# Two of the four stores of turned attention weights issued by ScalarE instead of SyncE

## The chip, the cores and the metric

The kernel runs on one core of a Trainium2 chip. The metric is the device time of one execution in microseconds (us), lower is better. The engines named here are TensorE (PE in the profile, its weight loads PEld), VectorE (DVE), ScalarE (ACT), GpSimd (POOL) and SyncE (SP). SyncE does no arithmetic; it issues transfers. A row whose engine reads SPq or ACTq is the issue of a transfer on that engine's queue.

## The reference

One Perceiver layer on 8 batches of 64 latent tokens of 512 values, in float32, with a context of 1601 rows of 512 values per batch: a cross attention, a self attention of 16 heads, and a mixture of 8 experts of which each token takes 2. The change lies in the cross attention:

```
q = (x @ Wq + bq)                      # 16 heads of 32
k, v = (ctx @ Wkv + bkv)               # 1601 rows each
attn = softmax(einsum('bhnd,bhkd->bhnk', q * SCALE, k))
out  = einsum('bhnk,bhkd->bhnd', attn, v)
```

The softmax is left unnormalised until the end: the kernel needs P, the exponentials of the scores less their row's maximum, with the 1601 rows of the context along the contraction for the second product. The scores come out with the tokens on the partitions, so P has to be turned.

## The kernel before, in words

**Precision.** Products are made from a high and a low part of each float32 operand. ScalarE writes the high part (it rounds), VectorE or GpSimd subtracts it from the original and so writes the low part.

**Tiling.** The 16 heads make 8 pairs; 2 heads of 64 tokens fill 128 partitions. The 1601 rows of the context are cut into chunk 0 (7 tiles of 128) and chunk 1 (6 tiles, 705 rows). So a batch has 16 passes, called pairs here: `g` = 0 to 7 in chunk 0, 8 to 15 in chunk 1. A loop over the first 7 batches (`batch(b)`, written once for each engine) runs 19 steps each: step `g` starts pair `g` where `g` < 16, and TensorE makes the outputs of pair `g` - 3. The last batch (`unit`) turns P on TensorE and is not touched by the change.

**One step, engine by engine.** Each engine executes its own list in the order written; semaphores tie them together.
- TensorE: scores of pair `g` into one of two buffers in PSUM (L1057), then the step's one or two pieces of K and V of the next chunk (L165 to L167, three banks in turn), then the outputs of pair `g` - 3 (L1069).
- VectorE: the negated maximum of the scores (L876), the sum of the two halves of the outputs of pair `g` - 4 (L869), in some steps two turnings of context (L722), then the turning of P, `Pe` to `Tt`, within 32x32 blocks (L889), and last the low parts of the step's pieces (L739 for K, L745 for V).
- ScalarE: the exponential of pair `g` into `Pe` (L692), the high part of the P that has come back turned, of pair `g` - 2 (L699), the high parts of the step's pieces (L585 for K, two instructions a piece; L589 for V), and context (L575).
- GpSimd: the low part of P (L552) and of the context (L536).
- SyncE: `store_groups` writes `Tt` to device memory in four transfers, one for each group of 32 partitions (L417), which moves the blocks to their places; `load_groups` reads it back as `PTr` once all four have landed (L425). Between the two stand the loads of the next context, of the queries, or the stores of outputs.

**What waits for what.** `Tt` exists once: VectorE turns P of pair `g` only when all four stores of pair `g` - 1 have landed. `Pe` exists once too: ScalarE's exponential of pair `g` waits for the turning of pair `g` - 1. VectorE's low part of a piece waits for ScalarE's high part of it. The stores wait for the turning of their pair, and for the load of two pairs before, which frees the place in device memory.

The pieces by step are set by `SLOTS_TURNED`: steps 0 to 7 hold K384 twice, K384 twice, V, V twice, K322 twice, K322, K322 and V, V twice; steps 8 to 15 hold K512, K512 twice, K512, V, V, V twice, K384, K384; steps 16 to 18 hold K384 twice, V, V twice. The number after K is the columns of the context in the piece.

Of the kernel before, what the change touches and what calls it, by code (L numbers as in the profile page):

```python
# [19 lines left out]
def f32(ap):  # L20

    return ap.bitcast(F32)


def perceiver_kernel(nc, x_in, ctx_in, Wq, bq, Wkv, bkv, Wproj, bproj,
# [9 lines left out]
    NP = NH // 2  # L35
# [27 lines left out]
    GROUPS = P // BLOCK  # L63
# [6 lines left out]
    p_dram = [nc.dram_tensor(f"p_groups{i}", [P, 4, 7 * 32], F32, kind="Internal").ap() for i in range(2)]  # L70
# [3 lines left out]
    with ExitStack() as whole:  # L74
        sems = {}

        def sem(name):
            if name not in sems:
                sems[name] = whole.enter_context(nc.semaphore(name))
            return sems[name]  # L80
# [282 lines left out]
        def program(block):  # L363
            def load_blocks(sp, b, c, s, groups=range(GROUPS)):

                t0, _ = SUBS[c][s]
                valid, _ = sub_cols(c, s)
                full = valid // BLOCK
                src = ctx_in[bass.ds(b, 1), :, :].rearrange("a k d -> (a k) d")
                of_group = src[t0 * P:t0 * P + full * BLOCK, :].rearrange("(n j) (g c) -> g j n c", j=BLOCK, g=GROUPS)  # L370
                for g in groups:
                    sp.dma_start(raw[s][g * BLOCK:(g + 1) * BLOCK, 0:full, :], of_group[g]) \
                        .then_inc(sem(f"raw_in{s}"), 16)
                if full * BLOCK < valid and GROUPS - 1 in groups:
                    assert valid == full * BLOCK + 1 and t0 * P + valid == CK
                    sp.dma_start(raw[s][0:P:BLOCK, full, :], src[CK - 1, :].rearrange("(g c) -> g c", g=GROUPS)) \
                        .then_inc(sem(f"raw_in{s}"), 16)
# [7 lines left out]
            def load_wkv(eng, half, groups):  # L385
                cols = slice(D * half, D * half + D)
                for g in groups:
                    eng.dma_start(Wkv_raw[g * BLOCK:(g + 1) * BLOCK, :, cols], wkv[g][:, :, cols]) \
                        .then_inc(sem(f"wkv_in{half}"), 16)
# [18 lines left out]
                        sp.dma_start(f32(dst[r0:r0 + HD, pairs, S * h:S * (h + 1)]),  # L408
                                     src[h][:, pairs, bass.ds(b * S, S)]).then_inc(sem(f"q_in{half}"), 16)

            def store_groups(sp, n, m):

                cols = BLOCK * CHUNK[m // NP][1]
                sp.wait_ge(sem("p_turned"), n + 2)
                sp.wait_ge(sem("p_loaded"), 16 * n + 1)
                for g in range(GROUPS):
                    sp.dma_start(p_dram[m % 2].rearrange("(q j) g e -> g j q e", q=GROUPS)[g][:, :, 0:cols],  # L417
                                 Tt[g * BLOCK:(g + 1) * BLOCK, :, 0:cols]).then_inc(sem("p_stored"), 16)

            def load_groups(sp, n, m):  # L420
# [14 lines left out]
            @block.sync  # L435
            def _(sp):
                load_blocks(sp, 0, 0, 0, (0, 1))
                load_wkv(sp, 0, (0, 1))
                sp.dma_start(bkc[:, :], bkv[0:D].rearrange("(j r) -> r j", r=64), allow_slow_non_contiguous=True).then_inc(sem("bk_in"), 16)
                load_wkv(sp, 1, range(GROUPS))  # L440
                sp.dma_start(x_tok[:, :, :], x_rows).then_inc(sem("x_in"), 16)
                sp.dma_start(Wq_raw[:, :, :], Wq.rearrange("(k p) n -> p k n", p=P)).then_inc(sem("wq_in"), 16)
                sp.dma_start(bqc[:, :], bq.rearrange("(m p) -> p m", p=P), allow_slow_non_contiguous=True).then_inc(sem("bq_in"), 16)
                sp.wait_ge(sem("ctx_turned"), KC)
                load_blocks(sp, 0, 0, 1)
                sp.wait_ge(sem("ctx_turned"), 2 * KC)
                load_blocks(sp, 0, 1, 0)

                sp.wait_ge(sem("q_split"), KC)
                sp.dma_start(q_dram[0].rearrange("(m p) t -> p m t", p=P), f32(q_hi[:, :, :])).then_inc(sem("q_out"), 16)  # L450
                sp.dma_start(q_dram[1].rearrange("(m p) t -> p m t", p=P), f32(q_lo[:, :, :])).then_inc(sem("q_out"), 16)
                sp.wait_ge(sem("q_out"), 32)
                sp.wait_ge(sem("zeroed"), 2)
                load_queries(sp, 0, 0)
                load_queries(sp, 0, 1)
                sp.wait_ge(sem("ctx_turned"), 3 * KC)
                load_blocks(sp, 0, 1, 1)
                sp.sem_inc(sem("u_free"), 1)
                sp.sem_inc(sem("p_stored"), 1)
                sp.sem_inc(sem("p_loaded"), 17)  # L460

                def batch(b):
                    n0 = pairs_before(b, 0)
                    for g in range(2 * NP + LAG):
                        if g < 2 * NP:
                            store_groups(sp, n0 + g, g)
                        if g == 1:
                            sp.wait_ge(sem("ctx_turned"), ctx_before(b, 0) + KC)
                            load_blocks(sp, b + 1, 0, 0, (0, 1))
                        elif g == 2:  # L470
                            load_blocks(sp, b + 1, 0, 0, (2, 3))
                        elif g == 5:
                            sp.wait_ge(sem("ctx_turned"), ctx_before(b, 1))
                            load_blocks(sp, b + 1, 0, 1, (0, 1))
                        elif g == 6:
                            load_blocks(sp, b + 1, 0, 1, (2, 3))
                        elif g == NP + 2:
                            store_outputs(sp, b, 0)
                        elif g == NP + 3:
                            sp.wait_ge(sem("ctx_turned"), ctx_before(b, 1) + KC)  # L480
                            load_blocks(sp, b + 1, 1, 0, (0, 1))
                        elif g == NP + 4:
                            load_blocks(sp, b + 1, 1, 0, (2, 3))
                        elif g == NP + 5:
                            sp.wait_ge(sem("s_made"), n0 + NP + 4)
                            load_query_part(sp, b + 1, 0, 0)
                        elif g == NP + 6:
                            load_query_part(sp, b + 1, 0, 1)
                        elif g == NP + 7:
                            sp.wait_ge(sem("ctx_turned"), ctx_before(b + 1, 0))  # L490
                            load_blocks(sp, b + 1, 1, 1, (0, 1))
                        if g < 2 * NP:
                            load_groups(sp, n0 + g, g)
                    load_blocks(sp, b + 1, 1, 1, (2, 3))
                    sp.wait_ge(sem("s_made"), n0 + 2 * NP)
                    load_query_part(sp, b + 1, 1, 0)
                    load_query_part(sp, b + 1, 1, 1)
                    store_outputs(sp, b, 1)

                with sp.Fori(0, BE) as b:  # L500
                    batch(b)
                sync_seam(sp)
                sync_heads(sp)
                sync_experts(sp)
# [63 lines left out]
            def _(act):  # L568
# [116 lines left out]
                def batch(b):  # L685
                    n0, kv0 = pairs_before(b, 0), kv_before(b, 0)
                    for g in range(2 * NP + LAG):
                        if g < 2 * NP:
                            c, i = g // NP, g % NP
                            act.wait_ge(sem("s_max"), n0 + g + 1)  # L690
                            act.wait_ge(sem("p_turned"), n0 + g + 1)
                            nc.scalar.activation(Pe[:, 0:VALID[c]], S_cols(c, 0, VALID[c], g % 2), ACT.Exp,  # L692
                                                 bias=stat[:, 0, c, i:i + 1], accum_out=stat[:, 1, c, i:i + 1]) \
                                .then_inc(sem("p_exp"), 1)
                        if 2 <= g < 2 * NP + 2:
                            m = g - 2
                            cols = BLOCK * CHUNK[m // NP][1]
                            act.wait_ge(sem("p_loaded"), 16 * (n0 + m) + 33)
                            nc.scalar.copy(PTb[m % 2][:, 0, :, 0:cols], PTr[m % 2][:, :, 0:cols]).then_inc(sem("p_hi"), 1)  # L699
                        for r in range(FIRST_PIECE[g], FIRST_PIECE[g + 1]):  # L700
                            kv_hi(kv0 + r, loop_kv_bank(r), *piece_at(r))
                        for c, i in blocks_at(g):
                            _, cc, s, k = unit_ctx(b, c, i)
                            blocks_hi(ctx_before(b, c) + i, cc, s, k)
# [1781 lines left out]
```

## Time and profile before

| | us |
|---|---|
| median of 3 runs (lowest, highest) | 1338.29 (1332.0, 1344.08) |
| the profiled execution, its own time | 1336.22 |
| span of that execution, first to last instruction | 1334.5 |
| PE busy | 1221.9 (92%) |
| DVE busy | 921.6 (69%) |
| ACT busy | 747.8 (56%) |
| POOL busy | 467.7 (35%) |

The span is what the instructions cover; the execution's own time is 1.7 us longer. Busy time is an average over stages with different limits, and matmuls are pipelined with modelled ends, so a PE that reads 92% is not at its peak. The issue of a transfer is not counted as busy time. What bounds a stage is read from the waits and from the order of time in it.

### The profile page before, as it was taken

Reading aid. Unit: us, or ns where it says so; the run is one execution under the profiler, and the core shown is the slowest. Engines: PE = TensorE matmul, PEld = TensorE weight load, DVE = VectorE, ACT = ScalarE, POOL = GpSimd, SP = SyncE. Lnnn points to the kernel's source line nnn. Section 1 sums busy time; section 2 is a strip of 40 time slices with the busy share of each in tenths; the row PEclk is TensorE's granted clock in tenths of the full one; section 3 lists DMA queues with packets and bytes.
Section 4 is the critical chain, followed back from the end, with each engine's and each line's share of the span. In section 5 each row is a group of like instructions: output and inputs, shape, how many; then the busy total and the mean of one; then the engine's idle time right before and its main releaser. Section 6 shows DMA issues by size and latency. Waiting matters only on the chain.

```text
span 1334.5 us, 20649 instructions
## 1 busy us (share of the span) xinstructions
PE 1221.9 (92%) x6397; PEld 1048.2 (79%) x6398; DVE 921.6 (69%) x1333; ACT 747.8 (56%) x1170; POOL 467.7 (35%) x335
## 2 busy tenths in 40 slices
PE   7899899989989999889989998987999899999998
PEld 5687787778778789778778777976787688888886
DVE  5567767667668657676676766777589836488885
ACT  5455556556556556555655655654323626588772
POOL 3324535435444443453443544264533210000002
PEclk9999999999999999899999999998999999999999
DMA  7356657657566575566665765593347458399993
GB/s 181 87 140 182 173 125 198 173 139 202 162 160 179 156 189 144 158 183 146 183 175 129 206 167 138 100 202 55 72 168 278 146 198 267 113 339 343 358 330 103
DMA packets 268774, 238.57 MB, mean 179 GB/s; under 512 B 74880, under 2 KB 215584, under 8 KB 268720
## 3 DMA queue, kind: packets, MB, share of 16 engines
q1 hardware_dynamic: 266112, 232.84, 61.8%
q0 software_dynamic: 1280, 4.20, 0.9%
q10 hardware_dynamic: 1344, 1.05, 0.3%
q8 instruction: 21, 0.34, 0.1%
q14 instruction: 17, 0.14, 0.0%
HBM read 170.42 MB, written 67.60 MB: 178 GB/s over the span
## 4 chain that ended last, share of the span: by engine, by line
PE 44%; DVE 21%; DMA 12%; issue 10%; SPq 7%; ACT 5%; DVEq 0%; ACTq 0%; POOL 0%
DMA p_groups<-Tt 9%; DVE Ks L739 6%; SPq L417 5%; PE ps_turn L165 4%; PE ps_turn L166 4%; PE ps_turn L167 4%; DVE stat L876 4%; DVE Tt L889 3%; PE ps_out L2419 3%; PE ps_out L2421 3%; PE ps_out L2420 3%; PE ps_scores L2395 3%; PE ps_scores L2393 3%; PE ps_scores L2394 2%; ACT Ks L585 2%
## 5 line engine op out<-in xcount | busy, mean ns | idle before, releaser
L552 POOL TENSOR_TENSOR PTb<-PTr,PTb 128x896 fp32r<-128x896 f32 (+1 forms) x112 | 222.4, 1986 | 302.3 <-ACT PTb L699 302.3
L692 ACT ACTIVATE Pe<-ps_scores,stat 128x896 f32<-128x896 f32 (+1 forms) x112 | 104.2, 931 | 214.7 <-DVE stat L876 214.7
L889 DVE STREAM_TRANSPOSE Tt<-Pe 128x896 f32<-128x896 f32 (+1 forms) x112 | 116.4, 1039 | 140.0 <-DMA p_groups<-Tt 123.2
L536 POOL TENSOR_TENSOR cT_lo<-cT_raw,cT_hi 128x384 fp32r<-128x384 f32 (+2 forms) x124 | 125.8, 1034 | 163.9 <-ACT cT_hi L575 163.9
L1069 PE MATMUL ps_out<-PTb,Vs 128*128 128x256 f32 x728 | 110.5, 290 | 66.1 <-DVE U L869 66.0
L739 DVE SCALAR_TENSOR_TENSOR Ks<-ps_turn,bkc,Ks 64x384 fp32r<-64x384 f32 (+2 forms) x224 | 141.7, 633 | 41.7 <-ACT Ks L585 37.1
L1069 PEld LDWEIGHTS ps_out<-PTb,Vs 128*128 128x128 f32 x728 | 100.4, 193 | 85.1 <-issue 80.2
L165 PE MATMUL ps_turn<-cT_hi,Wkv_hi 128*128 128x384 f32 (+2 forms) x448 | 156.6, 350 | 0.4 <-DVE Vs L745 0.4
L166 PE MATMUL ps_turn<-cT_lo,Wkv_hi 128*128 128x384 f32 (+2 forms) x448 | 156.2, 349 | 0.0
L167 PE MATMUL ps_turn<-cT_hi,Wkv_lo 128*128 128x384 f32 (+2 forms) x448 | 156.0, 348 | 0.0
L167 PE MATMUL ps_turn<-Wkv_hi,cT_lo 128*128 128x512 f32 (+1 forms) x364 | 142.9, 392 | 0.0
L166 PE MATMUL ps_turn<-Wkv_lo,cT_hi 128*128 128x512 f32 (+1 forms) x364 | 142.6, 392 | 0.0
L165 PE MATMUL ps_turn<-Wkv_hi,cT_hi 128*128 128x512 f32 (+1 forms) x364 | 142.5, 391 | 0.0
L2279 DVE TENSOR_TENSOR wu_lo<-wu_raw,wu_hi 128x2048 fp32r<-128x2048 f32 x56 | 126.5, 2287 | 20.1 <-ACT wu_hi L2096 20.0
L585 ACT ACTIVATE Ks<-ps_turn,bkc 64x384 fp32r<-64x384 f32 (+2 forms) x224 | 132.4, 591 | 4.2 <-PE ps_turn L167 1.8
L699 ACT CAST PTb<-PTr 128x896 fp32r<-128x896 f32 (+1 forms) x112 | 98.7, 882 | 56.9 <-DMA PTr<-p_groups 56.7
L876 DVE TENSOR_REDUCE stat<-ps_scores 128x1 f32<-128x896 f32 (+1 forms) x112 | 110.6, 987 | 7.0 <-DVE stats L897 3.2
L2096 ACT CAST wu_hi<-wu_raw 128x2048 fp32r<-128x2048 f32 x56 | 104.8, 1916 | 3.1 <-DMA wu_raw<-in_L_ffn_W_dram 3.0
L165 PEld LDWEIGHTS ps_turn<-cT_hi,Wkv_hi 128*128 128x128 f32 x448 | 87.0, 194 | 5.1 <-DVE Vs L745 0.7
L166 PEld LDWEIGHTS ps_turn<-cT_lo,Wkv_hi 128*128 128x128 f32 x448 | 86.8, 194 | 4.5
L167 PEld LDWEIGHTS ps_turn<-cT_hi,Wkv_lo 128*128 128x128 f32 x448 | 86.6, 193 | 4.6
L745 DVE TENSOR_TENSOR Vs<-ps_turn,Vs 128x512 fp32r<-128x512 f32 (+1 forms) x91 | 60.5, 676 | 41.9 <-ACT Vs L589 39.7
(425 smaller groups left out, 2627.2 us busy)
## 6 DMA issues: line engine op xcount, KB each, us to landing
wu_raw<-in_L_ffn_W_dram SPq DMA_DIRECT2D x64, 1024.0 KB, 6.7
p_groups<-Tt SPq DMA_DIRECT2D x224, 112.0 KB, 2.7
PTr<-p_groups SPq DMA_DIRECT2D x56, 448.0 KB, 3.4
p_groups<-Tt SPq DMA_DIRECT2D x224, 96.0 KB, 2.6
PTr<-p_groups SPq DMA_DIRECT2D x56, 384.0 KB, 3.6
raw<-in_ctx_dram SPq DMA_DIRECT2D x64, 192.0 KB, 3.7
raw<-in_ctx_dram SPq DMA_DIRECT2D x30, 256.0 KB, 4.2
raw<-in_ctx_dram SPq DMA_DIRECT2D x32, 160.0 KB
```

What stands on the lines that cost most here:

```text
L165: nc.tensor.matmul(out_ap, sh, mh, start=(i == 0), stop=False)
L166: nc.tensor.matmul(out_ap, sh, ml, start=False, stop=False)
L167: last = nc.tensor.matmul(out_ap, sl, mh, start=False, stop=(i == len(pairs) - 1))
L536: nc.gpsimd.tensor_tensor(cT_lo[s][:, k, 0:wide], cT_raw[s][:, k, 0:wide], f32(cT_hi[s][:, k, 0:wide]), ALU.subtract).then_inc(sem("ctx_lo ...
L552: nc.gpsimd.tensor_tensor(PTb[m % 2][:, 1, :, 0:cols], PTr[m % 2][:, :, 0:cols], f32(PTb[m % 2][:, 0, :, 0:cols]), ALU.subtract).then_inc( ...
L585: ins = nc.scalar.activation(Ks[c][0:64, 2 * i + h, o:o + wide], acc[64 * h:64 * h + 64, 0:wide], ACT.Identity, bias=bkc[:, 2 * i + h:2 * ...
L739: ins = nc.vector.scalar_tensor_tensor(out=Ks[c][64:128, j, o:o + wide], in0=acc[64 * h:64 * h + 64, 0:wide], scalar=bkc[:, j:j + 1], in1= ...
L876: nc.vector.tensor_reduce(stat[:, 0, c, i:i + 1], S_cols(c, 0, VALID[c], g % 2), AX.X, ALU.max, negate=True).then_inc(sem("s_max"), 1)
L889: nc.vector.transpose(Tt[:, :, 0:tiles * BLOCK].rearrange("p q (t i) -> p q t i", i=BLOCK), Pe[:, 0:tiles * P].rearrange("p (t q j) -> p q ...
L1069: ins = nc.tensor.matmul(psO_heads.rearrange("p (a g r) -> p a g r", a=2, g=GROUPS), Vs[c][0:M, t, i, :], PTb[m % 2][0:M, :, :, t * BLOCK: ...
L2096: nc.scalar.copy(wu_hi[v][:, :, :], wu_raw[v % RING][:, :, :]).then_inc(sem("wu_hi_done"), 1)
L2279: nc.vector.tensor_tensor(wu_lo[v][:, :, :], wu_raw[v % RING][:, :, :], f32(wu_hi[v][:, :, :]), ALU.subtract).then_inc(sem("wu_lo_done"), 1)
```

## The change

`store_groups` takes the engine and the groups that it is to issue. SyncE issues groups 0 and 1. ScalarE issues groups 2 and 3, in each step below 16, behind its rounding of P (L699) and ahead of the high parts of the step's pieces. Both engines wait for the turning of the pair and for the load of two pairs before. Shapes, bytes and the count of transfers stay.

```diff
-            def store_groups(sp, n, m):
+            def store_groups(eng, n, m, groups):
 
                 cols = BLOCK * CHUNK[m // NP][1]
-                sp.wait_ge(sem("p_turned"), n + 2)
-                sp.wait_ge(sem("p_loaded"), 16 * n + 1)
-                for g in range(GROUPS):
-                    sp.dma_start(p_dram[m % 2].rearrange("(q j) g e -> g j q e", q=GROUPS)[g][:, :, 0:cols],
+                eng.wait_ge(sem("p_turned"), n + 2)
+                eng.wait_ge(sem("p_loaded"), 16 * n + 1)
+                for g in groups:
+                    eng.dma_start(p_dram[m % 2].rearrange("(q j) g e -> g j q e", q=GROUPS)[g][:, :, 0:cols],
                                  Tt[g * BLOCK:(g + 1) * BLOCK, :, 0:cols]).then_inc(sem("p_stored"), 16)
...
-                            store_groups(sp, n0 + g, g)
+                            store_groups(sp, n0 + g, g, (0, 1))
...
+                        if g < 2 * NP:
+                            store_groups(act, n0 + g, g, (2, 3))
                         for r in range(FIRST_PIECE[g], FIRST_PIECE[g + 1]):
                             kv_hi(kv0 + r, loop_kv_bank(r), *piece_at(r))
```

ScalarE's rows of step 2, one piece of V, before the change (`Pe` is P, `PTr` is P back from device memory, `PTb` its rounded parts, `Vs` the parts of V; a wait stands at the row that waits):

```order
L692 ACTIVATE Pe,stat<-ps_scores,stat 128x896 [waits p_turned,s_max]
L698 ISA
L699 CAST PTb_79<-PTr_80 128x896 [waits p_loaded]
L581 REGISTER_ALU
L589 CAST Vs_74<-ps_turn 128x8x64 [waits kv_made]
```

The same step after the change:

```order
L692 ACTIVATE Pe,stat<-ps_scores,stat 128x896 [waits p_turned,s_max]
L698 REGISTER_ALU
L699 CAST PTb_79<-PTr_80 128x896 [waits p_loaded]
L414 REGISTER_ALU
L415 ISA [waits p_turned]
L417 DMA p_groups<-Tt 32x4x224 [waits p_loaded]
L417 DMA p_groups<-Tt 32x4x224
L581 REGISTER_ALU
L589 CAST Vs_74<-ps_turn 128x8x64 [waits kv_made]
```

The wait for the turning of this very pair (L415) and the two issues now stand between the rounding of P and the high part of V. VectorE's list is as before; in this step it reads:

```order
L876 TENSOR_REDUCE stat<-ps_scores 128x1 [waits s_made]
L887 REGISTER_ALU
L888 ISA [waits p_exp]
L889 STREAM_TRANSPOSE Tt<-Pe 128x896 [waits p_stored]
L734 REGISTER_ALU
L745 TENSOR_TENSOR Vs_74<-ps_turn,Vs_74 128x8x64 [waits kv_hi]
```

Nothing moved here: the low part of V follows the turning and waits for ScalarE's high part. On SyncE, in every step below 16, two of four issues are gone from the place ahead of the load of P:

```order
 L415 ISA [waits p_turned]
 L417 DMA p_groups<-Tt 32x4x224 [waits p_loaded]
-L417 DMA p_groups<-Tt 32x4x224 x3
+L417 DMA p_groups<-Tt 32x4x224
 L424 ISA [waits o_made]
 L425 DMA PTr_63<-p_groups 128x896 [waits p_stored]
```

The load (L425) keeps its place behind SyncE's own stores and its waits, for the outputs of two pairs before (L424) and for all four stores.

## Rows read from the trace of the kernel before

**Rows 1.** The page's head: span and number of instructions.
```profile
span 1334.5 us, 20649 instructions
```
**Rows 2.** Instructions of line 692, ScalarE: duration ns shortest/median/longest, first and last start.
```profile
L692 ACT ACTIVATE Pe<-ps_scores,stat x112: 849/930/1014, 78.3 to 809.3; 128x896 f32<-128x896 f32 x56, 128x705 f32<-128x705 f32 x56
```
**Rows 3.** The page's chain that ended last, share of the span by line.
```profile
DMA p_groups<-Tt 9%; DVE Ks L739 6%; SPq L417 5%; PE ps_turn L165 4%; PE ps_turn L166 4%; PE ps_turn L167 4%; DVE stat L876 4%; DVE Tt L889 3%; PE ps_out L2419 3%; PE ps_out L2421 3%; PE ps_out L2420 3%; PE ps_scores L2395 3%; PE ps_scores L2393 3%; PE ps_scores L2394 2%; ACT Ks L585 2%
```
**Rows 4.** Waits: engine and line, waited for; us in total, times, longest us.
```profile
DVE Tt L889 <- DMA p_groups<-Tt: 123.2, 68, 3.5
```
**Rows 5.** Instructions of line 876, VectorE, and what it sat idle for (us, times).
```profile
L876 DVE TENSOR_REDUCE stat<-ps_scores x112: 874/984/1093, 77.2 to 808.4; 128x1 f32<-128x896 f32 x56, 128x1 f32<-128x705 f32 x56
...
  PE ps_scores L1057: 2.0, 9
```
**Rows 6.** Busy us by engine, granted clock, transfer share, GB/s, in three stretches.
```profile
293.90:383.10 89.20, 81.36 (x441) 71.83 (x440) 66.78 (x98) 55.14 (x100) 42.83 (x29) 1.00 0.67 179
424.00:428.00 4.00, 1.08 (x8) 0.82 (x6) 3.87 (x8) 2.08 (x5) 3.42 (x3) 0.91 0.80 229
428.00:432.00 4.00, 3.82 (x14) 3.68 (x15) 3.53 (x7) 3.65 (x7) 2.26 (x2) 0.50 0.22 55
```
**Rows 7.** Timeline, VectorE, step 1: start us, us, instruction, idle before it.
```profile
301.19 1.11 DVE L889 STREAM_TRANSPOSE Tt<-Pe 128x896 f32<-128x896 f32 x1 [0.39 <-ACT Pe L692]
302.34 2.52 DVE L739 SCALAR_TENSOR_TENSOR Ks<-ps_turn,bkc,Ks 64x384 fp32r<-64x384 f32 x4
304.89 1.09 DVE L876 TENSOR_REDUCE stat<-ps_scores 128x1 f32<-128x896 f32 x1
```
**Rows 8.** Timeline, ScalarE: steps 1 and 2, the last step's exponential, the next batch's first.
```profile
299.96 1.01 ACT L692 ACTIVATE Pe<-ps_scores,stat 128x896 f32<-128x896 f32 x1 [1.84 <-DVE stat L876]
...
300.96 2.35 ACT L585 ACTIVATE Ks<-ps_turn,bkc 64x384 fp32r<-64x384 f32 x4
...
306.02 1.01 ACT L692 ACTIVATE Pe<-ps_scores,stat 128x896 f32<-128x896 f32 x1 [1.99 <-DVE stat L876]
...
378.99 0.85 ACT L692 ACTIVATE Pe<-ps_scores,stat 128x705 f32<-128x705 f32 x1 [1.57 <-DVE stat L876]
...
399.27 1.01 ACT L692 ACTIVATE Pe<-ps_scores,stat 128x896 f32<-128x896 f32 x1 [1.49 <-DVE stat L876]
```
**Rows 9.** Line 417, issues on SyncE, ns, and time to landing.
```profile
L417 SPq DMA_DIRECT2D p_groups<-Tt x448: 302/437/1328, 81.3 to 813.5; - x150
...
DMA to landing us min/median/max: 1.9/2.7/3.7
```
**Rows 10.** Timeline, ScalarE's own issues at the start.
```profile
0.79 0.99 ACTq L372 DMA_DIRECT2D raw<-in_ctx_dram  x2
```
**Rows 11.** Timeline, SyncE, the stores of step 1.
```profile
302.41 1.74 SPq L417 DMA_DIRECT2D p_groups<-Tt  x4
```
**Rows 12.** Instructions of line 889, VectorE.
```profile
L889 DVE STREAM_TRANSPOSE Tt<-Pe x112: 934/1024/1115, 80.1 to 811.1; 128x896 f32<-128x896 f32 x56, 128x768 f32<-128x768 f32 x56
```
**Rows 13.** Groups by shape, ScalarE, 293.9 to 399.6 us: busy us, mean ns, idle before.
```profile
L585 ACT ACTIVATE Ks<-ps_turn,bkc 64x384 fp32r<-64x384 f32 x16 | 9.2, 577 | 0.3 <-PE ps_turn L167 0.2
...
L589 ACT CAST Vs<-ps_turn 128x512 fp32r<-128x512 f32 x12 | 6.8, 586 | 3.7 <-PE ps_turn L167 3.6
...
L585 ACT ACTIVATE Ks<-ps_turn,bkc 64x512 fp32r<-64x512 f32 x8 | 5.5, 684 | 0.1
```
**Rows 14.** Groups by shape, VectorE, the same stretch.
```profile
L739 DVE SCALAR_TENSOR_TENSOR Ks<-ps_turn,bkc,Ks 64x384 fp32r<-64x384 f32 x16 | 9.8, 615 | 3.2 <-ACT Ks L585 2.8
...
L745 DVE TENSOR_TENSOR Vs<-ps_turn,Vs 128x512 fp32r<-128x512 f32 x12 | 8.0, 676 | 5.8 <-ACT Vs L589 5.5
...
L869 DVE TENSOR_REDUCE U<-ps_out 128x128 f32<-128x256 f32 x16 | 6.6, 415 | 0.2
L739 DVE SCALAR_TENSOR_TENSOR Ks<-ps_turn,bkc,Ks 64x512 fp32r<-64x512 f32 x8 | 6.0, 749 | 1.7 <-ACT Ks L585 1.6
...
L722 DVE STREAM_TRANSPOSE cT_raw<-raw 128x512 f32<-128x512 f32 x4 | 2.6, 687 | 0.0
```

## The prediction

> **What bounds the kernel now.** The page's head gives the span, 1334.5 us [rows 1]; the profiled execution took 1336.2 us, 0.16% under the median of the runs, 1338.3 us. The sum below is made against 1336.2 us. The change touches only the loop over the first seven batches, so I read that stretch alone: its first exponential starts at 78.3 us and its last at 809.3 us [rows 2].
>
> In the chain that ended last the reader is to see the stores of turned P (9%), their issue on SyncE (5%), and VectorE's lines 739, 876 and 889, with TensorE's matmuls in many small pieces [rows 3]. So the loop hangs on VectorE and on what VectorE waits for. The view of waits says what that is: the turning of P (line 889) waits 123.2 us in 68 of 112 pairs for the store of the pair before, because Tt is a single buffer [rows 4]. The opposite view matters as much: line 876, which needs TensorE's scores, waited 2.0 us for them in all 112 pairs together [rows 5]. TensorE is busy 81.4 us of 89.2 in the steps of one batch, at full clock [rows 6], and keeps ahead of VectorE.
>
> The timeline of one step shows the cycle [rows 7, 8]. VectorE finds the maximum (876), ScalarE takes the exponential (692), VectorE turns P (889), then subtracts for the pieces of K and V (739 or 745) and goes to the next maximum. Beside the turning, ScalarE already rounds those pieces: the four halves start at 300.96, VectorE's turning at 301.19, so the first piece is ready when the turning ends, and line 739 follows at 302.34 without a gap. From exponential to exponential that step takes 306.02 - 299.96 = 6.06 us, and the parts add up: 1.23 to the start of the turning, 1.11 for it, 2.52 for the subtractions and 1.13 from the maximum to the next exponential, with 0.07 between them.
>
> **Removed.** SyncE issues two stores fewer in each of 112 pairs. Issues take 0.437 us in the median, and the last of the four lands 2.7 us later [rows 9]. So the store of a pair is complete about 0.87 us sooner, if ScalarE's two are as early. Nothing else on SyncE moves: its loads of P and of the context come after its own two stores as before, and the load of a pair still waits for all four.
>
> **Added.** ScalarE gets, in each of 16 steps, a wait for the turning of the same pair, and two issues. The second wait, on the load of two pairs before, costs nothing: the rounding ahead of it has waited for that load already. In the first two steps of a batch there is no rounding ahead, and the hold is longest. Queued behind the hold are the roundings of that step's pieces (585, 589); behind these VectorE's subtractions; behind these the next maximum; behind that the next exponential. What ran beside the turning now stands in line behind it.
>
> The price of an issue on ScalarE is not seen in the loop. The nearest rows are its own two at the program's start: 0.99 us for two [rows 10]. SyncE's bound it: 2 x 0.302 = 0.60 us from below, 2 x 0.437 = 0.87 us in the median; 1.328 us is the single longest [rows 9]. I take 0.99 us, as it is the same engine. The hop from the turning's end to the first issue is SyncE's: 302.41 - 301.19 - 1.11 = 0.11 us [rows 7, 11].
>
> **The sum.** The new step is a chain of hard dependences, so I add it up afresh instead of correcting the old one. Fixed part for seven tiles: 1.23 to the turning, 1.11, hop 0.11, two issues 0.99, and 1.13 from maximum to exponential, 4.57 us. For six tiles the exponential, the turning and the maximum are shorter by about 0.16, 0.14 and 0.21 us (shortest against longest in [rows 2, 5, 12]): 4.06 us. To this comes the first piece's rounding, a hop of 0.1, and all subtractions of the step, with the means of [rows 13, 14]; a piece of K is two instructions on each engine, and K of 322 columns, which has no row here, goes by the line through 384 and 512: 0.525 and 0.55 us an instruction.
>
> - K of 384 columns: 1.15 + 0.1 + 1.23 = 2.48 us, two of them 3.71; K of 322: 2.25, two 3.35; K of 512: 2.97, two 4.47.
> - V: 0.59 + 0.1 + 0.68 = 1.37 us, two 2.04; K of 322 with V 2.93.
>
> Steps 0 to 7 hold two K384, two K384, V, two V, two K322, K322, K322 with V, two V: 21.4 us, with 8 x 4.57 together 58.0. Steps 8 to 14 hold K512, two K512, K512, V, V, two V, K384: 17.7 us, with 7 x 4.06 together 46.1. In five of these steps VectorE turns context ahead of P: maximum, sum of outputs and two turnings take 1.09 + 0.41 + 2 x 0.69 = 2.88 us there [rows 14], against 1.13 + 1.23 = 2.36 that the chain allows, so P is shifted by at most 0.5 us. I take 0.2 for each, as instructions overlap a little at their ends: 1 us. Together 105 us from the exponential of step 0 to that of step 15.
>
> Before, the seven batches span 809.3 - 78.3 = 731.0 us. From the last exponential of a batch to the first of the next lie 399.27 - 378.99 = 20.3 us [rows 8], six times, which leaves (731.0 - 121.7) / 7 = 87.0 us. So each batch loses 18 us, seven lose 126. The end of a batch gains nothing I can count on: its last V comes from TensorE, which must first make the outputs of pair 14, and these hang on VectorE's sum after step 16's pieces. The forecast is 1336.2 + 126 = **1462 us**, against the median of the runs 1464 us, 9% slower.
>
> The 123 us of waits for stores are not a credit beside this; they vanish inside the new cycle. From the end of one turning to the start of the next the shortest new step, V in chunk 1 (5.4 us), leaves 4.4 us, while hop, two issues and landing take 0.11 + 0.99 + 2.7 = 3.8 us. That cover is thin: a landing at its longest, 3.7 us, would stall three or four V steps of a batch by 0.4 us, 10 us in all. TensorE hides its work too: 81.4 us in a stretch that becomes 105.
>
> **Rivals.**
> *The stores decide, and it is faster.* If the pieces' rounding were not needed right after the turning, only the store would count: 68 waits x 0.87 = 59 us less, **1277 us**. For it: no other wait of VectorE is as long [rows 4]. Against: line 739 starts 0.04 us after the turning's end [rows 7], so any hold shows at once. It decides only where a step's store wait exceeds the hold and the rounding behind it, 1.1 + 0.6 us or more; the mean wait is 123.2 / 112 = 1.1 us a pair. I give 0.04.
> The Trainium skill (DMA: Bandwidth & Descriptors, Issuing engines are not separate DMA queues) says that starting transfers on several engines saves only sequencer time for starting them, usually little beside the transfer; taken alone it makes this rival's 59 us the most that the change can move. No run so far tests it here; beside it the rows set the hold.
>
> *The issues cost ScalarE almost nothing.* Then only the wait for the turning is left: 105 - 15 x 0.99 = 90.1 us, 3.1 more than now, seven times: **1358 us**. Against: ScalarE's own two took 0.99 us [rows 10]. 0.05.
>
> *TensorE's clock falls as well.* In the loop before, after four microseconds with TensorE busy 1.08 us, the granted clock of the next four was 0.50, the lower level of 1.2 GHz [rows 6]. The new steps leave TensorE idle more often. Each such fall costs 2 us of its work; the spare time is 105 - 81.4 = 23.6 us in a batch, so the first 11 or 12 falls in a batch are free. With one in each of 15 steps 6.4 us are over: 45 us more, **1507 us**. 0.12.
>
> *The change doesn't do what it says.* The rows of the order show the two issues on ScalarE directly; 0.01, at 1336 us.
>
> **The numbers.** My forecast has 0.78. Its own range comes from the issue: 0.60 us for two gives 105 x 0.39 = 41 us less, 1421; 0.87 gives 1449; above it stand the late landings (10 us) and instructions of ScalarE's queue between wait and issue that I left out, 0.1 us in 105 steps, 10 us: 1485. Taking in part of the clock's case the range is **1412 to 1515 us**. Below it lie the first two rivals, above it a worse clock. A measurement of this kernel tells about 1% (13 us) from no change: faster 0.04, same 0.03 (no effect, or the cheap issue with some store time won back), slower 0.93.
>
> **What would show it.** In the new profile line 889 should wait hardly at all for the stores, and lines 739 and 745 should wait for 585 and 589 in nearly every step, by about 1.7 us for V and 2.3 us for K384. ScalarE's first rounding should start some 1.1 us after the turning's end; two K384 steps should read 8.3 us and V steps of chunk 0 5.9 us between exponentials. The stretch after 809 us should keep its length. The forecast is wrong if the pieces' rounding starts right after the turning's end (cheap issues), if line 889 still waits on stores for tens of microseconds, or if line 876 begins to wait for TensorE's scores.

## The result

The changed kernel takes 1460.0 us in the median (1456.5 to 1466.8), the kernel before 1340.6 us; the ratio is 1.0915, with a 95% interval of 1.0874 to 1.0955. The profiled execution took 1460.2 us; the forecast for it was 1462 us.

Head of the page of the changed kernel, and its chain that ended last, by line:

```profile
span 1458.4 us, 20761 instructions
...
DVE stat L878 5%; DVE Tt L891 5%; PE ps_turn L165 5%; PE ps_turn L166 5%; PE ps_turn L167 5%; DVE Ks L741 4%; ACTq L417 4%; DMA p_groups<-Tt 4%; ACT Ks L585 3%; PE ps_out L1071 3%; PE ps_out L2421 2%; PE ps_out L2423 2%; PE ps_out L2422 2%; PE ps_scores L2395 2%; PE ps_scores L2397 2%
```

The change put two lines ahead of VectorE's code, so lines of VectorE and TensorE are higher by two: 878 answers to 876 before, 891 to 889, 741 to 739, 747 to 745. Against [rows 3] the store falls from 9% to 4%, SyncE's issue leaves the list, and ScalarE's issue (ACTq) enters it with 4%.

Where the time went is read from the loop's ends. Instructions of line 692 in the changed kernel (columns as in [rows 2]):

```profile
L692 ACT ACTIVATE Pe<-ps_scores,stat x112: 849/930/1014, 79.1 to 933.8; 128x896 f32<-128x896 f32 x56, 128x705 f32<-128x705 f32 x56
```

From the first exponential to the last it is 854.7 us, against 731.0: 123.7 us more, and the executions differ by 1460.2 - 1336.2 = 123.9. So outside the loop only 0.2 us is left. The waits of the changed kernel (columns as in [rows 4]):

```profile
DVE Ks L741 <- ACT Ks L585: 192.2, 91, 3.6
...
DVE Vs L747 <- ACT Vs L589: 121.6, 72, 3.1
...
DVE Tt L891 <- DMA p_groups<-Tt: 24.9, 19, 2.0
```

The same waits for ScalarE in the kernel before, and its exponential of step 3, which follows the rows of steps 1 and 2 in [rows 8]:

```profile
DVE Ks L739 <- ACT Ks L585: 55.4, 46, 4.1
...
DVE Vs L745 <- ACT Vs L589: 52.4, 34, 3.2
```

```profile
310.19 1.01 ACT L692 ACTIVATE Pe<-ps_scores,stat 128x896 f32<-128x896 f32 x1 [1.76 <-DVE stat L876]
```

VectorE's wait for the stores fell from 123.2 us [rows 4] to 24.9, and its waits for ScalarE's parts of K and V rose from 55.4 + 52.4 = 107.8 us to 192.2 + 121.6 = 313.8. Steps 1 and 2 of one batch show how; first ScalarE, then VectorE, in order of time:

```profile
338.80 1.01 ACT L692 ACTIVATE Pe<-ps_scores,stat 128x896 f32<-128x896 f32 x1 [1.81 <-DVE stat L878]
...
341.25 0.85 ACTq L417 DMA_DIRECT2D p_groups<-Tt  x2
342.22 2.36 ACT L585 ACTIVATE Ks<-ps_turn,bkc 64x384 fp32r<-64x384 f32 x4 [2.32 <-issue]
...
347.10 1.01 ACT L692 ACTIVATE Pe<-ps_scores,stat 128x896 f32<-128x896 f32 x1 [1.81 <-DVE stat L878]
...
348.10 0.93 ACT L699 CAST PTb<-PTr 128x896 fp32r<-128x896 f32 x1
349.55 0.85 ACTq L417 DMA_DIRECT2D p_groups<-Tt  x2
350.50 0.58 ACT L589 CAST Vs<-ps_turn 128x512 fp32r<-128x512 f32 x1 [1.48 <-PE ps_turn L167]
352.84 1.01 ACT L692 ACTIVATE Pe<-ps_scores,stat 128x896 f32<-128x896 f32 x1 [1.76 <-DVE stat L878]
```

```profile
340.03 1.11 DVE L891 STREAM_TRANSPOSE Tt<-Pe 128x896 f32<-128x896 f32 x1 [0.39 <-ACT Pe L692]
343.42 2.52 DVE L741 SCALAR_TENSOR_TENSOR Ks<-ps_turn,bkc,Ks 64x384 fp32r<-64x384 f32 x4 [2.28 <-ACT Ks L585]
...
348.33 1.11 DVE L891 STREAM_TRANSPOSE Tt<-Pe 128x896 f32<-128x896 f32 x1 [1.26 <-ACT Pe L692]
351.12 0.69 DVE L747 TENSOR_TENSOR Vs<-ps_turn,Vs 128x512 fp32r<-128x512 f32 x1 [1.68 <-ACT Vs L589]
```

The turning ends at 341.14; ScalarE's two issues run from 341.25 to 342.10, its first part of K starts at 342.22, and VectorE, idle for 2.28 us, goes on at 343.42. In [rows 7, 8] the same gap was 0.04 us. The label "PE ps_turn" on ScalarE's 1.48 us at 350.50 is put down by the profile; the end of the issues at 350.40 is what fits. Step 1 takes 8.30 us where it took 6.06, step 2 5.74 where it took 4.17.

Line 878 and line 417 of the changed kernel, from the views of single lines:

```profile
L878 DVE TENSOR_REDUCE stat<-ps_scores x112: 875/987/1093, 77.9 to 932.9; 128x1 f32<-128x896 f32 x56, 128x1 f32<-128x705 f32 x56
...
  DVE stats L899: 3.2, 6
```

```profile
L417 ACTq DMA_DIRECT2D p_groups<-Tt x224: 309/418/1963, 82.1 to 936.4; - x112
L417 SPq DMA_DIRECT2D p_groups<-Tt x224: 302/433/1835, 82.1 to 937.2; - x112
...
DMA to landing us min/median/max: 1.8/3.3/4.3
```

VectorE's maximum has no row for a wait on TensorE's scores any more (2.0 us in [rows 5]). An issue is 0.418 us on ScalarE and 0.433 us on SyncE, and the median store now lands 3.3 us after its issue, not 2.7 [rows 9]. All four stores of a pair count on one semaphore, and the view puts its counts down to the issues in their order, so with two queues the figure of a single store is rough. The last count is not: all four have landed 4.53 us after the end of the turning (median of the 112 pairs, from the counts of that semaphore in the trace), against 4.24 before. One batch as a stretch (columns as in [rows 6]):

```profile
330.50:435.00 104.50, 83.70 (x418) 71.76 (x416) 63.14 (x92) 52.82 (x94) 40.21 (x27) 0.95 0.58 151
```

TensorE is busy 83.7 us of 104.5, and its mean granted clock is 0.95, against 1.00 in the batch of [rows 6].

### The profile page after: what moved, and what is told of

Its sections match the earlier page's. It is cut to its first block, busy times and chain, and to the rows that moved or that the text cites. A ratio compares the mean times of both kernels' runs of the same rounds, so it can differ in the third digit from the quotient of the medians.

```text
span 1458.4 us, 20761 instructions
## 1 busy us (share of the span) xinstructions
PE 1263.7 (87%) x6397; PEld 1073.1 (74%) x6398; DVE 920.1 (63%) x1333; ACT 755.3 (52%) x1170; POOL 467.8 (32%) x335
## 4 chain that ended last, share of the span: by engine, by line
PE 43%; DVE 24%; issue 12%; DMA 8%; ACT 6%; ACTq 5%; SPq 2%; POOL 1%; DVEq 0%; POOLq 0%
DVE stat L878 5%; DVE Tt L891 5%; PE ps_turn L165 5%; PE ps_turn L166 5%; PE ps_turn L167 5%; DVE Ks L741 4%; ACTq L417 4%; DMA p_groups<-Tt 4%; ACT Ks L585 3%; PE ps_out L1071 3%; PE ps_out L2421 2%; PE ps_out L2423 2%; PE ps_out L2422 2%; PE ps_scores L2395 2%; PE ps_scores L2397 2%
## 5 line engine op out<-in xcount | busy, mean ns | idle before, releaser
L1071 PE MATMUL ps_out<-PTb,Vs 128*128 128x256 f32 x728 | 121.9, 310 | 112.0 <-DVE U L871 106.1
L1071 PEld LDWEIGHTS ps_out<-PTb,Vs 128*128 128x128 f32 x728 | 106.2, 208 | 139.6 <-issue 128.2
L165 PE MATMUL ps_turn<-cT_hi,Wkv_hi 128*128 128x384 f32 (+2 forms) x448 | 163.6, 365 | 23.5 <-DVE Vs L747 18.6
L166 PE MATMUL ps_turn<-cT_lo,Wkv_hi 128*128 128x384 f32 (+2 forms) x448 | 161.5, 360 | 0.0
L167 PE MATMUL ps_turn<-cT_hi,Wkv_lo 128*128 128x384 f32 (+2 forms) x448 | 160.3, 358 | 0.0
L165 PE MATMUL ps_turn<-Wkv_hi,cT_hi 128*128 128x512 f32 (+1 forms) x364 | 146.2, 402 | 12.2 <-DVE Ks L741 12.2
L165 PEld LDWEIGHTS ps_turn<-cT_hi,Wkv_hi 128*128 128x128 f32 x448 | 91.6, 205 | 32.1 <-DVE Vs L747 20.4
L699 ACT CAST PTb<-PTr 128x896 fp32r<-128x896 f32 (+1 forms) x112 | 98.5, 879 | 26.6 <-DMA PTr<-p_groups 26.5
L589 ACT CAST Vs<-ps_turn 128x512 fp32r<-128x512 f32 (+1 forms) x91 | 51.2, 587 | 91.4 <-issue 44.6
L166 PEld LDWEIGHTS ps_turn<-cT_lo,Wkv_hi 128*128 128x128 f32 x448 | 91.3, 204 | 4.5
```

The source lines that it names most:

```text
L165: nc.tensor.matmul(out_ap, sh, mh, start=(i == 0), stop=False)
L166: nc.tensor.matmul(out_ap, sh, ml, start=False, stop=False)
L167: last = nc.tensor.matmul(out_ap, sl, mh, start=False, stop=(i == len(pairs) - 1))
L1071: ins = nc.tensor.matmul(psO_heads.rearrange("p (a g r) -> p a g r", a=2, g=GROUPS), Vs[c][0:M, t, i, :], PTb[m % 2][0:M, :, :, t * BLOCK: ...
```

## The experiments

The theory is the hold: ScalarE's parts of K and V stand behind a wait and two issues, and VectorE, with all that follows, stands behind them. The first rivals are that the split of the stores over two queues is slow by itself, and that of wait and issues only one counts.

**Behind the pieces.** Against the changed kernel:

```diff
-                        if g < 2 * NP:
-                            store_groups(act, n0 + g, g, (2, 3))
                         for r in range(FIRST_PIECE[g], FIRST_PIECE[g + 1]):
                             kv_hi(kv0 + r, loop_kv_bank(r), *piece_at(r))
+                        if g < 2 * NP:
+                            store_groups(act, n0 + g, g, (2, 3))
```

> ScalarE still issues two of the four stores and still waits for the turning, but behind its rounding of the step's pieces of K and V instead of ahead of it. Theory (the hold: what costs is that the pieces' rounding stands behind the wait and the issues): the loss of 122 us goes away as a whole, and as VectorE's 123 us of waits for stores get shorter by up to 0.87 us in 68 steps, less what the longer landing (3.3 instead of 2.7 us) takes back, it comes out a little under the kernel before: 1315 us, 1295 to 1345. Rival (the split over two queues itself is slow, since stores now land 0.6 us later): the split is kept, so most of the loss stays: over 1400 us. Rival (the clock, 0.958 instead of 0.986): it says nothing of the order on ScalarE; it would have to follow the steps' length.

Measured: 1331.0 us against 1337.2, ratio 0.9953 (0.9926 to 0.9979). The whole loss is gone, with the split kept, so the split is not its cause. It even beats the kernel before, by half a per cent, but not by the 22 us that I expected. Its waits, its landing time (view of line 417), and a K step and a V step of ScalarE in order of time:

```profile
DVE Tt L891 <- DMA p_groups<-Tt: 118.9, 69, 3.5
...
DVE Ks L741 <- ACT Ks L585: 58.8, 55, 3.8
...
DVE Vs L747 <- ACT Vs L589: 53.5, 34, 3.2
```

```profile
DMA to landing us min/median/max: 1.8/3.0/4.8
```

```profile
298.56 1.76 ACT L585 ACTIVATE Ks<-ps_turn,bkc 64x384 fp32r<-64x384 f32 x3
300.01 0.37 ACTq L417 DMA_DIRECT2D p_groups<-Tt  x1
300.33 0.58 ACT L585 ACTIVATE Ks<-ps_turn,bkc 64x384 fp32r<-64x384 f32 x1
300.40 0.46 ACTq L417 DMA_DIRECT2D p_groups<-Tt  x1
...
305.44 0.58 ACT L589 CAST Vs<-ps_turn 128x512 fp32r<-128x512 f32 x1
306.07 0.85 ACTq L417 DMA_DIRECT2D p_groups<-Tt  x2
```

Two things are to be seen. VectorE's wait for the stores hardly fell (118.9 against 123.2 us), though the last issue ends 0.96 us after the turning in the median, not 1.94: all four stores have landed 4.22 us after the turning, against 4.24 before. The landing takes longer by nearly all that the issues save. And the issues at 300.01 and 300.40 run while ScalarE's engine is still at its parts of K, which stand ahead of them in its list. The sequencer issues; the engine works on what it was given before.

**Wait alone, and issues alone.** Both against the changed kernel. The first run puts `act.wait_ge(sem("p_turned"), n0 + g + 2)` in the place of ScalarE's stores. The second puts two transfers there, from the constant tile `Wkv_hi` to spare memory, without that wait. SyncE issues all four stores in both. The second run's edit, in part:

```diff
                         if g < 2 * NP:
-                            store_groups(act, n0 + g, g, (2, 3))
+                            spare_stores(act, n0 + g, g)
...
-                            store_groups(sp, n0 + g, g, (0, 1))
+                            store_groups(sp, n0 + g, g, range(GROUPS))
```

> SyncE issues all four stores as before; ScalarE only waits for the turning of the pair, at the place where the change put wait and issues. Theory (the hold, made of a wait and of two issues): a step of the changed kernel less about 0.95 us for the issues, but not under 5.6 us, where four issues and the landing end last (0.11 + 1.75 + 2.7 + 1.1): 95 us from the exponential of step 0 to that of step 15, against 86.7 before and 104.2 with the change: 1395 us, 1370 to 1410. Rival (the issues are the whole cost, since ScalarE would be rounding P until the turning is nearly done anyway): within 10 us of the kernel before, about 1340 us. Rival (the two queues are the cost): 1340 us too.

Measured: 1390.4 us, ratio 1.0396 (1.0364 to 1.0428). This is as the theory of the hold had it; the rivals that lay the cost on the issues or on the two queues had 1340. VectorE's waits for the stores are 76.7 us here, so part of the step is again set by the stores.

> SyncE issues all four stores as before; ScalarE issues, at the place where the change put them, two further transfers of the same shapes from a constant tile to memory that nobody reads, without waiting for the turning. Theory (the hold): the issues alone take 0.9 us of ScalarE ahead of the pieces, of which about 0.5 us lies beside the turning; 95 us from step 0 to step 15, against 86.7 before: 1395 us, 1370 to 1415. Rival (the wait is the whole cost, the issues are nearly free): 1340 to 1350 us, by the added transfers alone. Rival (the split over two queues): the stores are not split, but both queues are at work, so landings grow to 3.3 us and line 889 waits longer: the time is then found in waits for the stores, not for line 585 and 589.

Measured: 1353.2 us, ratio 1.0110 (1.0074 to 1.0147). This is not what the theory said (1395); the rival's range of 1340 to 1350 us is nearly met. The run's waits and one step of ScalarE (line 703 is the exponential, 710 the rounding of P, 426 the spare issue):

```profile
DVE Tt L902 <- DMA p_groups<-Tt: 138.3, 70, 3.6
...
DVE Ks L752 <- ACT Ks L596: 55.6, 46, 4.1
DVE Vs L758 <- ACT Vs L600: 54.4, 38, 2.5
```

```profile
203.12 1.01 ACT L703 ACTIVATE Pe<-ps_scores,stat 128x896 f32<-128x896 f32 x1 [1.99 <-DVE stat L889]
203.29 0.79 ACTq L426 DMA_DIRECT2D p_spare<-Wkv_hi  x2
...
204.11 0.93 ACT L710 CAST PTb<-PTr 128x896 fp32r<-128x896 f32 x1
204.94 0.59 ACT L600 CAST Vs<-ps_turn 128x512 fp32r<-128x512 f32 x1
```

In the program the issues stand behind the rounding of P; on the chip they run during the exponential, ahead of both, and the part of V follows the rounding without a gap. So they cost the engine nothing; VectorE's waits for 596 and 600 stand where they stood before. What the run lost shows in VectorE's waits for the stores, 15 us more, where the third rival had looked for it; its landing of 3.3 us did not come, the median is 2.7 us. Whether the added bytes or the second queue at work make these 15 us was not tried apart.

**The wait there, the issues behind.** This asks which of the two makes an issue cost time. Against the run behind the pieces:

```diff
+                        if g < 2 * NP:
+                            act.wait_ge(sem("p_turned"), n0 + g + 2)
                         for r in range(FIRST_PIECE[g], FIRST_PIECE[g + 1]):
                             kv_hi(kv0 + r, loop_kv_bank(r), *piece_at(r))
                         if g < 2 * NP:
                             store_groups(act, n0 + g, g, (2, 3))
```

> The wait for the turning stands where the change put it, ahead of the pieces; the two issues stand behind the pieces. Theory (the wait keeps the pieces from ScalarE's engine; an issue costs it time only when the engine has no work queued ahead of it, as right behind that wait): as with the wait alone, 1390 us, 1378 to 1398. Rival (an issue takes its 0.42 us from the engine at either place): 1440 to 1460 us, as the change.

Measured: 1393.1 us, ratio 1.0428 (1.0402 to 1.0455), as with the wait alone. ScalarE in a V step:

```profile
328.35 0.59 ACT L589 CAST Vs<-ps_turn 128x512 fp32r<-128x512 f32 x1 [0.52 <-DVE Tt L893]
328.45 0.80 ACTq L417 DMA_DIRECT2D p_groups<-Tt  x2
330.70 1.01 ACT L692 ACTIVATE Pe<-ps_scores,stat 128x896 f32<-128x896 f32 x1 [1.76 <-DVE stat L880]
```

The engine idles 0.52 us for the turning, then rounds V while the sequencer issues. In the changed kernel the same idle stretch is 1.48 us: the 0.96 us between them are the two issues, paid in full because nothing was queued behind which they could run.

**Half the dose.** One store on ScalarE (`(3,)`), three on SyncE (`(0, 1, 2)`), the wait as in the change.

> Half the dose: ScalarE issues one store behind the same wait, SyncE three. Theory (the hold): the wait stays, one issue of 0.42 us is gone from each of 105 steps, 44 us: 1416 us, 1400 to 1430. Rival (the issues are the whole cost): half of the loss goes, 1400 us; (the wait is the whole cost): nothing changes, 1455 to 1465 us. Rival (the split): one of four on the second queue, so about half the loss, 1400 us.

Measured: 1420.4 us, ratio 1.0604 (1.0575 to 1.0633). The wait stays, one issue of two goes: the theory's 1416 fits best. The rivals at 1400 us, the split and the issues as the whole cost, had fallen already.

**What is left to gain.** Two runs ask whether SyncE's late issues (it stands at the load of the pair before) can be avoided by ScalarE issuing all four stores behind the pieces, in every step, or in five, `(5, 6, 7, 9, 11)`. Against the run behind the pieces; in these steps SyncE issues none, and its load of P also waits for the load before:

```diff
+    ALL_ON_ACT = tuple(range(2 * NP))
...
-                            store_groups(act, n0 + g, g, (2, 3))
+                            store_groups(act, n0 + g, g, range(GROUPS) if g in ALL_ON_ACT else (2, 3))
```

> ScalarE issues all four stores, behind its rounding of the pieces; SyncE issues none, and its load of a pair also waits for the load before to have landed. In the runs so far ScalarE's issues behind the pieces start 0.11 us after the turning's end, while SyncE's start up to 1.4 us late in steps 7, 9 and 11, where it still stands at the load of the pair before. Theory (behind the pieces an issue costs ScalarE's engine nothing, and what is left to gain is SyncE's lateness): two of these steps (7 and 11) are followed by a wait for the store, about 2.4 us a batch: 1320 us, 1305 to 1332, under the kernel before. Rival (issues cost ScalarE's engine 0.42 us each wherever they stand): over 1360 us. Rival (the time to the last landing rules, whoever issues): 1331 to 1340 us.

Measured: 1377.1 us, ratio 1.0311 (1.0288 to 1.0334).

> As the run with two stores behind the pieces, but in steps 5, 6, 7, 9 and 11, where SyncE is late, ScalarE issues all four. Theory (SyncE's lateness is what can still be gained): 1315 to 1325 us, the least of all. Rival (the time to the last landing rules): 1331 us, as with two behind the pieces in all steps.

Measured: 1347.1 us, ratio 1.0081 (1.0056 to 1.0106). Both miss, on the wrong side of the kernel before. Waits of the run with all four on ScalarE (line 895 turns P, 696 is the exponential), then ScalarE in step 2, then SyncE:

```profile
DVE Tt L895 <- DMA p_groups<-Tt: 168.5, 76, 5.0
...
ACT Pe L696 <- DMA PTr<-p_groups: 72.3, 24, 4.2
```

```profile
321.62 2.00 ACTq L418 DMA_DIRECT2D p_groups<-Tt  x4
323.72 1.01 ACT L696 ACTIVATE Pe<-ps_scores,stat 128x896 f32<-128x896 f32 x1 [2.14 <-DMA PTr<-p_groups]
```

```profile
320.90 0.85 SPq L373 DMA_DIRECT2D raw<-in_ctx_dram  x2
```

Four issues take 2.0 us, and the next exponential stands behind them: it starts 0.10 us after the last. The 72.3 us are named after a load, but the exponential waits for none. Beyond VectorE's maximum, which it needs anyway, ScalarE's exponentials start 23 us late in all; in the kernel before none does. But behind every late one the turning still waits for the stores of the pair before, so the lateness by itself cost nothing: the landing decides. All four stores have landed 4.79 us after the turning, against 4.24, though the last issue ends no later (1.96 against 1.94 us), and VectorE's waits for them rose from 123.2 to 168.5 us. SyncE, which no longer waits for the turning, sends two loads of context at 320.90, ahead of the stores; before they went behind them. That these loads delay the landing is likely, but was not tried by itself. Of the rivals of the first run, the time to the last landing (1331 to 1340 us) had the place, but its price was too low, as the landing itself came later. The other, an issue that costs ScalarE's engine 0.42 us wherever it stands (over 1360 us), has the number, but not the place.

**Who sets the landing.** SyncE's load of a pair goes out when the stores of that pair have landed, which is when VectorE starts the next turning; so it is in flight beside the next pair's stores. Two runs issue it behind those stores instead, with four stores on SyncE (against the kernel before) and with two on each (against the run behind the pieces). The last load of a batch also waits for the load before. The edit of the first, in part:

```diff
                             store_groups(sp, n0 + g, g)
+                        if 1 <= g <= 2 * NP:
+                            load_groups(sp, n0 + g - 1, g - 1)
...
-                        if g < 2 * NP:
-                            load_groups(sp, n0 + g, g)
```

> The kernel before (all four stores on SyncE), but SyncE issues the load of a pair right behind the stores of the next pair instead of ahead of them. Question: why did the 0.87 us of issue time, saved with two stores behind the pieces, not shorten VectorE's wait for the stores (118.9 against 123.2 us)? Theory A (the load of the pair before is in flight beside the stores, on the same transfer engines, and sets when they land): the stores land earlier, VectorE's wait for them falls below 90 us; the loads come about 2.9 us later against the turning, so ScalarE's rounding of P waits for them in most steps, at 1 us each, and the pieces behind it: 1350 us, 1325 to 1400. Theory B (the stores' own bytes set it): VectorE's wait stays at 110 to 130 us and the time rises by the late loads alone: 1380 to 1420 us.

Measured: 1421.1 us, ratio 1.0620 (1.0585 to 1.0655). Its waits, and its landing time (view of line 417):

```profile
ACT PTb L702 <- DMA PTr<-p_groups: 144.9, 89, 4.7
...
DVE Tt L892 <- DMA p_groups<-Tt: 4.3, 4, 1.3
```

```profile
DMA to landing us min/median/max: 1.8/2.0/3.2
```

> Two stores on ScalarE behind the pieces, two on SyncE, and SyncE issues the load of a pair right behind its two stores of the next pair. Theory A (the load in flight sets when the stores land): the load starts 0.9 us after the turning instead of 1 us before it; VectorE's wait for the stores falls below 80 us; ScalarE's rounding of P waits a little more: 1310 to 1340 us, and less than with four on SyncE. Theory B (the stores' own bytes set it): the wait stays at 110 to 120 us, 1340 to 1380 us.

Measured: 1416.3 us, ratio 1.0567 (1.0520 to 1.0613); landing 2.3 us in the median, VectorE's wait for the stores 9.5 us. With the load behind four stores a store lands in 2.0 us instead of 2.7, and VectorE's wait all but vanishes, as theory A had it. The steps grew longer too, which lowers that wait by itself, so the landing time is the cleaner sign: all four have landed 3.59 us after the turning, against 4.24. Longer steps alone do not do that, as the run with the wait alone shows: 94.7 us from step 0 to step 15, against 94.3 here, and 4.24 us. But the load ahead is not the whole. With two stores on each engine the last issue ends 0.93 us sooner than with four on SyncE, and the last landing comes only 0.25 us sooner, at 3.34 us. There the load goes out 1.04 us after the turning and so runs beside the stores again; whether it or the stores' own bytes take the rest was not tried apart. The forecasts of the time missed, and by time alone theory B, 1380 to 1420 us for the first run, was nearer. The late loads cost more than I put down, 144.9 us of ScalarE's waits instead of 56.7, and each batch's end, from the last exponential to the next first, grew from 20.6 to 25.4 us in the mean of six.

## Why the prediction was right, and where a step was off

- **The sum.** It said 105 us from step 0 to step 15 and 87.0 before. Measured are (854.7 - 6 x 20.7) / 7 = 104.4 us, 20.7 us being the mean of the six ends of batches, and by the same means 86.8 before, with ends of 20.6. Steps 1 and 2 were put at 8.28 and 5.94 us; they took 8.30 and 5.74 us. In the mean of seven batches the steps with K alone lie within 0.25 us of their sums: there every term stood in line behind the one before. That the total fits so closely is in part luck. Steps of V without a wait for the stores came out 0.2 to 0.5 us shorter than summed (steps 2, 3, 7 and 11), and step 12, where line 891 does wait for the stores, 0.9 us longer. A slip of adding changes nothing: the upper end from the issue is 1462 + 10 + 10 = 1482, not 1485 us.
- **The hold** is shown, by the run behind the pieces: taking the hold away takes the whole loss away.
- **The price of an issue** was read as time of ScalarE's engine, 0.99 us for two, wherever they stand. In this place it held (0.85 us, and 0.23 us of hops at its ends). As a rule it is wrong: without the wait the two issues added no hold at all, and the forecast built on it for the issues alone, 1395 us, missed by 42. The rival of cheap issues, 1358 us, did not come about for the same reason: behind that wait the engine has nothing queued. Its price was too low besides: with the wait alone the kernel took 1390 us, as it still waits 76.7 us for the stores, a term that the rival left out. The Trainium skill (PSUM — Partial Sum Buffer, Engine vs sequencer instructions) separates instructions of an engine's datapath from those that only its sequencer executes; the issues at 203.29 us, during the exponential, behave as the second kind.
- **"The store of a pair is complete about 0.87 us sooner"** failed. In the changed kernel the last issue ends 0.74 us sooner (1.20 against 1.94 us after the turning), and all four have landed 0.29 us later. With the hold gone they land at 4.22 us instead of 4.24, and VectorE's wait for the stores went from 123.2 to 118.9 us only. So the faster rival's 59 us were not to be had by this split. The Trainium skill's rule (DMA: Bandwidth & Descriptors, Issuing engines are not separate DMA queues) fits: starting transfers on several engines saves only sequencer time. Here 6 us, 0.5%, came of it.
- **The cover of 3.8 us** for the stores was mis-sized by the same term: from the turning to the last landing it took 4.53 us, so line 891 still waits 24.9 us, all of it in steps 8, 12 and 13. I had written "hardly at all" and 10 us at most, and had named tens of microseconds there as a sign of being wrong. That sign came; the time hid it, as the steps of V were put too long.
- **The clock** fell from 1.00 in the batch of [rows 6] to 0.95, at no cost that the waits show: line 878 does not wait for TensorE's scores. Between the two levels, 0.95 is an estimated tenth of the stretch at the lower one, under three of the rival's falls in a batch where eleven are free.

## What to carry to other kernels

Before an issue is moved to an engine that computes, read what it must wait for and what stands behind it in that engine's list: the wait stops the sequencer, the engine's queue runs dry, and the issues then cost their full time and hold up all work behind them. Put such a wait behind the work that others need; there both wait and issues run beside it, as long as the issues end before the engine's next work could start: two ended before every next exponential here, four did not. And look at the landing before the issue: here an issue that ended 0.98 us sooner landed as late as before.

## What the runs showed of the hardware

Transfer issues on ScalarE run beside its engine's work: two issues of 0.79 us took place during an exponential of 1.01 us that stood ahead of them, and left no gap. Behind a wait that ended with nothing queued two issues cost 0.96 us of idle time. And splitting the four stores of a pair (112 or 96 KB each) over two queues ended their issue 0.98 us sooner, but not their landing: 4.22 us after the turning in the median, against 4.24 on one queue. With the load of P moved behind them on one queue it was 3.59 us.
